# Row maxima of attention scores: even and unpaired scores taken by one VectorE instruction over two PSUM banks

### Which function is being tuned?

```python
h = maximum(layernorm(x), 0)                       # 1354 x 128
q = (h @ Wq.T).reshape(128, 1354, 8)               # 128 heads, 8 numbers for each query
k = (h @ Wk.T).reshape(128, 1354, 8)
v = (h @ Wv.T).reshape(128, 1354, 8)
a = einsum('dnh,dmh->dnm', q, k) * 128 ** -0.5
a = softmax(a + adj + adj, axis=2)                 # adj: 1354 x 1354
x = x + einsum('dnm,dmh->dnh', a, v).reshape(1354, 1024) @ Wo.T
```

### What does the change do?

The even scores and the unpaired scores of a tile now lie side by side in two neighbouring PSUM banks (932 columns, 842 in the lead-in). VectorE takes them in one instruction, which adds the relu differences, and zeros behind these, and keeps the maximum; its sums are written over the scores in PSUM. The buffer for the differences is lengthened from 512 to 932, and GpSimd sets its tail to zero. TensorE writes the scores of a tile with three matmuls in place of two (420, 422 and 90 columns, together as many as before), after the one semaphore that says that VectorE has taken the whole tile before; the unpaired scores are no longer written in the iteration of the differences, but in the one behind it, with the even scores. The step that joined a query's two partial maxima becomes a plain negation. The third part of the shifted scores now reads its operands from the other half of TensorE's rows.

```diff
@@ -256,14 +257,14 @@
         earlier_sb = sb("earlier_sb", [P, 2])
         ident = sb("ident", [P, P])
         wpair_sb = sb("wpair_sb", [P, H, D // 2])
-        diff = [sb(f"diff{b}", [P, LEAD_PAIRS]) for b in range(2)]
+        diff = [sb(f"diff{b}", [P, DIFFW]) for b in range(2)]
 
 
         q_ops = [sb(f"q_ops{b}", [P, PADN], F16) for b in range(3)]
         k_ops = [sb(f"k_ops{b}", [P, PADN], F16) for b in range(3)]
         pair_ops = [sb(f"pair_ops{b}", [P, LEAD_PAIRS], F16) for b in range(3)]
         v_sb = [sb(f"v_sb{b}", [P, TILES * VROW]) for b in range(2)]
-        part_max = [sb(f"part_max{b}", [P, TILES, 2]) for b in range(2)]
+        part_max = [sb(f"part_max{b}", [P, TILES]) for b in range(2)]
         neg_max = [sb(f"neg_max{b}", [P, TILES], F16) for b in range(2)]
         o_sb = sb("o_sb", [P, SUMW])
         o_edge = sb("o_edge", [VROW, EDGE])
@@ -310,9 +311,8 @@
         ops_loaded = [sem(f"ops_loaded{b}") for b in range(3)]
         v_loaded = [sem(f"v_loaded{b}") for b in range(2)]
         neg_max_placed = [sem(f"neg_max_placed{b}") for b in range(2)]
-        diff_ready, relu_ready = sem("diff_ready"), sem("relu_ready")
-        singles_ready, singles_maxed = sem("singles_ready"), sem("singles_maxed")
-        evens_ready, pairs_maxed = sem("evens_ready"), sem("pairs_maxed")
+        diff_ready, relu_ready, tail_zeroed = sem("diff_ready"), sem("relu_ready"), sem("tail_zeroed")
+        rest_ready, keys_maxed = sem("rest_ready"), sem("keys_maxed")
         neg_max_ready = sem("neg_max_ready")
         shifted_ready, exp_done = sem("shifted_ready"), sem("exp_done")
         first_ready, first_done = sem("first_ready"), sem("first_done")
@@ -351,7 +351,8 @@
 
             first = m <= TILES
             n, a = pairs_of(m), t_ps if first and m % 2 else s_ps
-            return (a[:, 0, 0:n], a[:, 1, 0:n], a[:, 2, 0:N - 2 * n]), 2 if first or m == TILES + 1 else 1
+            rest = a[:, 1:3, :].rearrange("p b c -> p (b c)")
+            return (a[:, 0, 0:n], rest), 2 if first or m == TILES + 1 else 1
 
         def pool_queries(h, i):
 
@@ -548,6 +549,8 @@
             pads = [buf[:, N:PADN] for buf in k_ops] + [buf[:].bitcast(F32) for buf in pair_ops] + [buf[:] for buf in v_sb + part_max]
             for part in pads:
                 nc.gpsimd.memset(part, 0.0).then_inc(pads_set, 1)
+            for buf in diff:
+                nc.gpsimd.memset(buf[:, LEAD_PAIRS:DIFFW], 0.0).then_inc(tail_zeroed, 1)
             pool.wait_ge(xt_ready, 1)
 
             tt, ts = nc.gpsimd.tensor_tensor, nc.gpsimd.tensor_scalar
@@ -604,8 +607,16 @@
                 pool.wait_ge(exp_done, c + 1)
                 part = probs_extra[A, t0:t1, :]
                 tt(part, part, adj[A, t0:t1, N - EXTRA:N], ALU.mult).then_inc(extra_probs, 1)
+            def zero_tail(m):
+
+                pool.wait_ge(keys_maxed, m + 1)
+                nc.gpsimd.memset(diff[m % 2][:, PAIRS:LEAD_PAIRS], 0.0).then_inc(tail_zeroed, 1)
+
+            zero_tail(len(FIRST_MAXIMA) - 2)
             for h in range(1, HEADS + 1):
                 for t in range(TILES):
+                    if (h, t) == (1, 1):
+                        zero_tail(len(FIRST_MAXIMA) - 1)
                     if t == V_TURN and h < HEADS:
                         weigh_v(h + 1)
                     pool.wait_ge(exp_done, parts_before(h) + 2 * t + 1)
@@ -749,7 +760,7 @@
                 act.wait_ge(diff_ready, m + 1)
                 if m >= 2:
 
-                    act.wait_ge(pairs_maxed, m - 1)
+                    act.wait_ge(keys_maxed, m - 1)
                 nc.scalar.activation(diff[m % 2][:, 0:pairs_of(m)], max_ps(m)[0][0], ACT.Relu).then_inc(relu_ready, 1)
 
 
@@ -1044,29 +1055,23 @@
                         next_maximum()
 
 
-            def single_maximum(h, s):
+            def key_maximum(h, s):
 
                 m = TURN[h, s]
-                dve.wait_ge(singles_ready, m + 1)
-                nc.vector.reduce_max(part_max[h % 2][:, s, 1:2], max_ps(m)[0][2], AX_X).then_inc(singles_maxed, 1)
-
-            def pair_maximum(h, s):
-
-                m = TURN[h, s]
-                dve.wait_ge(evens_ready, m + 1)
+                dve.wait_ge(rest_ready, m + 1)
                 dve.wait_ge(relu_ready, m + 1)
-
-                d = diff[m % 2][:, 0:pairs_of(m)]
-                nc.vector.tensor_tensor_reduce(out=d, in0=max_ps(m)[0][1], in1=d, scale=1.0, scalar=LOWEST, op0=ALU.add, op1=ALU.max,
-                                               accum_out=part_max[h % 2][:, s, 0:1]).then_inc(pairs_maxed, 1)
-
-            def join_parts(h):
+                dve.wait_ge(tail_zeroed, 2 + min(2, max(0, m + 1 - len(FIRST_MAXIMA))))
+
+                rest = max_ps(m)[0][1][:, 0:N - pairs_of(m)]
+                nc.vector.tensor_tensor_reduce(out=rest, in0=rest, in1=diff[m % 2][:, 0:N - pairs_of(m)], scale=1.0, scalar=LOWEST, op0=ALU.add, op1=ALU.max,
+                                               accum_out=part_max[h % 2][:, s:s + 1]).then_inc(keys_maxed, 1)
+
+            def negate_maxima(h):
                 b, n = h % 2, max_tiles(h)
-                dve.wait_ge(singles_maxed, TURN[h, n - 1] + 1)
-                dve.wait_ge(pairs_maxed, TURN[h, n - 1] + 1)
+                dve.wait_ge(keys_maxed, TURN[h, n - 1] + 1)
                 if h >= 2:
                     dve.wait_ge(neg_max_placed[b], placed_of(h - 2))
-                nc.vector.tensor_reduce(neg_max[b][:, 0:n], part_max[b][:, 0:n, :], AX_X, ALU.max, negate=True).then_inc(neg_max_ready, 1)
+                ts(neg_max[b][:, 0:n], part_max[b][:, 0:n], -1.0, None, ALU.mult).then_inc(neg_max_ready, 1)
 
             def side_product(h, t):
 
@@ -1119,8 +1124,7 @@
                 tt(y_rows[rows, i, :], mine_x[rows, i, :], y[rows, :], ALU.add).then_inc(y_added, 1)
 
             for u, (h, s) in enumerate(FIRST_MAXIMA[:1 + TILES]):
-                single_maximum(h, s)
-                pair_maximum(h, s)
+                key_maximum(h, s)
                 next_maximum()
 
                 if u == 1:
@@ -1130,36 +1134,26 @@
                     dve.wait_ge(top_turned, 1)
                     nc.vector.tensor_reduce(top_one[:], adj_ps[0:1, 0:ROWS], AX_X, ALU.min).then_inc(top_found, 1)
                 elif u == EXTRA_TURN:
-                    join_parts(0)
+                    negate_maxima(0)
                 elif u == 8:
                     dve.wait_ge(top_spread, 1)
                     ts(neg_top[:], adj_ps[:, P:P + 1], 2.0, None, ALU.mult).then_inc(neg_top_ready, 1)
-            join_parts(1)
-
-            def first_lead(first, last):
-                for h, s in FIRST_MAXIMA[first:last]:
-                    single_maximum(h, s)
-                    if (h, s) != FIRST_MAXIMA[-1]:
-                        pair_maximum(h, s)
-
-            first_lead(1 + TILES, 2 + TILES)
-
-            first_lead(2 + TILES, len(FIRST_MAXIMA))
+            negate_maxima(1)
+            for h, s in FIRST_MAXIMA[1 + TILES:-1]:
+                key_maximum(h, s)
             dve.wait_ge(e_ready, TILES)
 
             for h in range(1, HEADS + 1):
                 for i in range(TILES):
-                    ahead, pairs, before = after_tile(h, i), pairs_beside(h, i), tile_before(h, i)
+                    pairs, before = pairs_beside(h, i), tile_before(h, i)
                     if before:
                         third_product(*before)
                     if i == (LAG if h < HEADS else LAST_LAG) - 1:
                         copy_sums(h - 1)
-                    if ahead:
-                        single_maximum(*ahead)
                     if pairs:
-                        pair_maximum(*pairs)
+                        key_maximum(*pairs)
                         if pairs[1] == TILES - 1:
-                            join_parts(pairs[0])
+                            negate_maxima(pairs[0])
                     if (h, i) == (HEADS, TILES - 1):
                         side_product(h, i)
                     k = (h - 1) * TILES + i - QUIET
@@ -1297,7 +1291,7 @@
                 m = TURN[h, s]
                 if s == 0:
                     pe.wait_ge(ops_loaded[h % 3], ops_of(h))
-                (diff_ps, _, _), ago = max_ps(m)
+                (diff_ps, _), ago = max_ps(m)
                 if m >= ago:
                     pe.wait_ge(relu_ready, m - ago + 1)
                 else:
@@ -1306,23 +1300,21 @@
                     pe.wait_ge(high_done, 7 * (m + 1))
                 mm(diff_ps, max_queries(h, s, GROUPS[0]), pair_ops[h % 3][0:MAX_ROWS, 0:pairs_of(m)], start=True, stop=True).then_inc(diff_ready, 1)
 
-            def single_scores(h, s):
+            def rest_scores(h, s):
 
                 m = TURN[h, s]
-                (_, _, single_ps), ago = max_ps(m)
+                (_, rest), ago = max_ps(m)
                 if m >= ago:
-                    pe.wait_ge(singles_maxed, m - ago + 1)
+                    pe.wait_ge(keys_maxed, m - ago + 1)
+                n = pairs_of(m)
```

(29 more changed lines are left out.)

### Where does the old version spend its time?

One profiled execution on the slowest core, in us unless ns is written; L12 is line 12 of the kernel. 1 busy time (PEld: TensorE's weight loads), 2 busy tenths in 40 slices (PEclk: granted clock), 3 DMA queues, 4 the chain that ended last, 5 costly groups with the idle time before them and its releaser, 6 DMA issues. The chain is left out here.

```text
span 399.9 us, 9439 instructions; the slowest of 8 cores (399.4 to 399.9 us)
## 1 busy us (share of the span) xinstructions
PE 389.7 (97%) x3203; PEld 160.0 (40%) x3203; DVE 378.3 (95%) x937; ACT 367.3 (92%) x636; POOL 333.9 (83%) x276
## 2 busy tenths in 40 slices
PE   7999989999999999999999999999999999999997
PEld 3665924443333333333333333333333333333344
DVE  8797999899999999999999999999999999999783
ACT  6868897799999999999999999999999999998881
POOL 4021465699999999999999999999999999999991
PEclk9899999999999999999999999999999999999999
DMA  6999447401010101010101010101010101010100
GB/s 183 262 350 314 132 87 153 99 19 37 16 39 11 40 13 39 11 40 12 39 12 40 13 39 13 40 11 40 13 40 11 40 12 40 17 42 12 32 2 10
DMA packets 25469, 23.76 MB, mean 59 GB/s; under 512 B 18735, under 2 KB 21977, under 8 KB 24910
## 3 DMA queue, kind: packets, MB, share of 16 engines
q1 hardware_dynamic: 25422, 23.16, 22.3%
HBM read 19.55 MB, written 3.51 MB: 58 GB/s over the span
## 5 line engine op out<-in xcount | busy, mean ns | idle before, releaser
L613 POOL TENSOR_TENSOR ring<-ring,adj_sb 124x722 f32<-124x722 f32 x176 | 302.5, 1737 | 7.9 <-ACT ring L809 2.1
L809 ACT ACTIVATE ring<-t_ps 124x842 f32<-124x842 f32 (+1 forms) x176 | 146.6, 833 | 0.2 <-issue 0.2
L1372 PE MATMUL o_ps<-ring,v_sb 124*9 124x339 f32 (+4 forms) x1408 | 133.1, 450 | 1.1 <-DVE o_sb L1088 0.7
L1051 DVE TENSOR_REDUCE part_max<-s_ps 128x1 f32<-128x510 f32 (+1 forms) x171 | 114.2, 668 | 1.1 <-PE s_ps L1316 0.6
L1060 DVE CUSTOM_DVE_ANT_0 diff<-s_ps,diff 128x422 f32<-128x422 f32 (+1 forms) x171 | 101.3, 592 | 1.1 <-ACT diff L753 0.6
L1344 PE MATMUL t_ps<-q_ops,k_ops 64*128 64x512 f16 (+1 forms) x440 | 101.1, 380 | 0.5 <-ACT ring L809 0.2
L753 ACT ACTIVATE diff<-s_ps 128x422 f32<-128x422 f32 (+1 forms) x171 | 90.2, 528 | 6.6 <-PE s_ps L1307 2.6
L1316 PE MATMUL s_ps<-k_ops,q_ops 63*128 63x510 f16 (+1 forms) x171 | 71.9, 420 | 0.0
L1307 PE MATMUL s_ps<-pair_ops,q_ops 63*128 63x422 f16 (+1 forms) x171 | 66.6, 390 | 0.2 <-ACT diff L753 0.2
L1325 PE MATMUL s_ps<-k_ops,q_ops 63*128 63x422 f16 (+1 forms) x171 | 62.1, 363 | 0.8 <-DVE part_max L1060 0.6
L1081 DVE TENSOR_TENSOR ring<-t_ps,adj_sb 124x512 f32<-124x512 f32 x88 | 60.2, 684 | 1.9 <-ACT t_ps L814 1.9
(11 more groups left out here) (212 smaller groups left out, 353.8 us busy)
## 6 DMA issues: line engine op xcount, KB each, us to landing
adj_sb<-in_adj_t SPq DMA_DIRECT2D x2, 2708.0 KB, 22.8
k_ops<-k_split SPq DMA_DIRECT2D x68, 42.3 KB, 2.0
q_ops<-q_split SPq DMA_DIRECT2D x32, 84.6 KB, 2.5
adj_sb<-in_adj_t SPq DMA_DIRECT2D x1, 2031.0 KB, 33.2
ring<-in_wqk SPq DMA_DIRECT2D x1, 1024.0 KB, 18.4
ring<-in_adj_mine SPq DMA_DIRECT2D x1, 1001.0 KB, 12.4
v_sb<-v_rows SPq DMA_DIRECT2D x17, 47.6 KB
o_cols<-o_sb SPq DMA_DIRECT2D x45, 11.9 KB
```

What stands on the lines that cost most here:

```text
L613: tt(probs[t][A, cols], probs[t][A, cols], adj[A, t, cols], ALU.mult).then_inc(pool_probs, 1)
L809: nc.scalar.activation(probs[i][A, first:EDGES[2]], pair_ps[A, first:EDGES[2]], ACT.Exp, scale=SCALE).then_inc(exp_done, 1)
L1051: nc.vector.reduce_max(part_max[h % 2][:, s, 1:2], max_ps(m)[0][2], AX_X).then_inc(singles_maxed, 1)
L1372: ins = mm(o_ps[32 * c:32 * c + VROW, at:at + w], v_sb[b][0:ROWS, t * VROW:(t + 1) * VROW], probs[t][0:ROWS, c0:c0 + w], start=t == 0, sto ...
```

### How fast was the old version?

| | before |
|---|---|
| time, median of 3 runs | 401.99 us (401.95 to 402.05) |
| span of the profiled execution (slowest core) | 399.9 us |
| spans of the 8 cores | 399.4 to 399.9 us |
| TensorE matmul busy | 389.7 us (97%) |
| VectorE busy | 378.3 us (95%) |
| ScalarE busy | 367.3 us (92%) |
| GpSimd busy | 333.9 us (83%) |
| granted TensorE clock, mean | 0.996 to 1.000 |

### What happened to the run time?

The kernel now needs 1.6% more time.

| | before | after |
|---|---|---|
| time | 402.02 us (401.95 to 402.25) | 408.41 and 408.80 us |
| ratio after / before | | 1.0162, 95% interval 1.0146 to 1.0179 |
| span of the profiled execution, slowest core | 399.9 us | 407.0 us |
| median span of the 8 cores | 399.8 us | 405.0 us |
| VectorE busy, slowest core | 378.3 us, 937 instructions | 381.2 us, 760 instructions |

The kernel became 1.6% slower.

A forecast was written before the change was run, and what follows sets the result against it. VectorE was taken to bound the middle stage, GpSimd next: of 0.06 to 0.09 us saved per tile at most 0.06 counts, about half eaten, leaving 0.03 over some 160 tiles, 5 us off: 397.0 us, range 391.5 to 403.0.

The forecast's parts named there:

- Step 1: Middle stage: VectorE has the least room, 79.60 of 80 us busy; at most 0.06 us per tile of its saving reaches the end.
- Step 2: VectorE, each tile: the merged 932-element instruction takes 1.02 to 1.05 us where two took 1.11, 0.06 to 0.09 us off.
- Step 3: Merged VectorE instruction: writing its sums to PSUM and reading 932 instead of 422 SBUF elements costs nothing much.
- Step 4: TensorE: one more matmul of 90 columns and scores waiting for the whole instruction eat about half, leaving 0.03 us per tile.
- The rival that was named: That wait, the PE pair and merged instruction loop, delaying scores 0.03 us per tile over 160 tiles: 407 us; slower 0.20.
- 0.05 us per tile: VectorE, middle stage: copying the sums and joining the maxima cost about 0.05 us per tile over a head.
- Step 5: Outside the middle stage: the lead-in and the tail stay as they are.

### Why was the prediction wrong?

**The main cause.** The kernel became slower, from 402.0 to 408.6 us, because the change couples VectorE and TensorE more tightly than before. One instruction over both banks releases both only when all of it has ended; TensorE's score matmuls for the next tile wait for that, and ahead of the next tile's shifted scores they hold up everything behind them in TensorE's order. VectorE and TensorE then pass one set of banks back and forth in 1.73 us at the least, where a tile lasts 1.78 us. An instruction that VectorE has to fit in once a head no longer finds room. The copy of the sums (0.4 us) made its tile 0.15 us longer than before the change, and with one column copied in place of 339 this tile fell from 1.87 to 1.71 us. The other once-a-head instruction is the negation of the maxima, and there the change itself added a cost: a tensor_scalar on SBUF in place of a tensor_reduce ended only when GpSimd's running product ended. With the tensor_reduce put back, in the changed kernel with more filling matmuls in its lead-in, the time fell by 2.0 us, from 408.5 to 406.5 us, and the tile to 1.75 us, next to 1.74 before the change. With this, and with the merged instruction cut to 512 of 932 columns, a head of 11 tiles took 19.50 us, against 19.86 after the change and 19.57 before it. Over the 15 or so heads of the middle stage these two tiles make 4.4 us, and on core 1, which kept its clock, they are the whole loss: its span grew from 399.9 to 404.2 us. The span of the slowest core grew by 7.1 us (399.9 to 407.0); the rest of it arose ahead of the second head, 0.8 us as on the median core and some 2 us beside a low clock of that core alone.

**Step 1, that VectorE has the least room and that what is taken off it reaches the end: failed.** VectorE was busy 99.5% of the middle stage, but it set no pace. With VectorE relieved until it was idle for 13 of 80 us (the merged instruction on 512 columns, the tensor_reduce put back), two ordinary tiles took 3.54 us, as in the kernel before. The pace is read from the timeline of the kernel before, slowest core, from the end of one exponential at 201.09 us:

```profile
200.22 0.87 ACT L809 ACTIVATE ring<-t_ps 124x842 f32<-124x842 f32 x1
...
201.16 0.41 PE L1344 MATMUL t_ps<-q_ops,k_ops 64*128 64x512 f16 x2
...
201.50 0.28 PE L1357 MATMUL t_ps<-adj_sb,ident_half 124*128 124x120 f16 x2
...
201.71 0.76 PE L1372 MATMUL o_ps<-ring,v_sb 124*9 124x339 f32 x8
...
202.40 0.39 PE L1307 MATMUL s_ps<-pair_ops,q_ops 63*128 63x422 f16 x1
...
202.83 0.52 ACT L753 ACTIVATE diff<-s_ps 128x422 f32<-128x422 f32 x1
...
203.24 0.59 ACT L814 ACTIVATE t_ps<-t_ps 124x512 f32<-124x512 f32 x1
...
203.76 0.87 ACT L809 ACTIVATE ring<-t_ps 124x842 f32<-124x842 f32 x1
```

An exponential frees the banks; TensorE writes the next shifted scores, adds the adjacency, takes the weighted sums and forms the differences; ScalarE takes their relu, the third part and the next exponential but one, which ends at 204.63. This is 3.54 us for two tiles, almost without a gap, and neither VectorE nor GpSimd stands in it. TensorE waited 27.7 us in all for these exponentials from 80 to 360 us, and 3.9 us for VectorE's maxima. That this loop sets the pace was read from the trace and agrees with the run that freed VectorE; no run shortened the loop itself.

**Step 2, the cost of the merged instruction (1.02 to 1.05 us): right, at the upper end.** It costs 1.05 us from start to start. By the pace that the prediction gave (1.1 ns an element and 0.05 us fixed) 932 elements come to 1.08 us, so by these figures the saving was 0.03 to 0.04 us, not 0.06 to 0.09; 0.06 us was measured. That its end comes at 1.14 us, and that this end is what TensorE waits for, was not in the sum.

**Step 3, that the writes to PSUM and the 932 elements read from SBUF cost nothing: right.** GpSimd's products took 1737 ns before and 1736 ns after. On the same point the Trainium skill, page "SBUF — State Buffer", section "Who interferes with whom", says that an instruction of VectorE with at most one SBUF input, outside its two-port modes, does not contend with GpSimd; the traces agree, by these two numbers.

**Step 4, that the wait for the whole instruction eats about half of the gain: the size failed, and with it the sign.** There was no gain for it to eat. The rival that was named, this wait with the matmuls behind it at 0.03 us per tile and 407 us, had the mechanism. Measured over all tiles it is 4.4 us / 176 = 0.025 us, but not spread: it falls on two tiles a head, and about half of it belongs to the negation, so that its 407 us came near is in part luck.

**What was left out: the negation.** It was taken for part of 0.05 us per tile and its change of instruction was not looked at. The tensor_scalar took 0.30 us on 11 numbers a row, 0.89 us when it came earlier in GpSimd's product (with the merged instruction on 512 columns), and ended 0.03 us behind that product both times; as a tensor_reduce it took 0.17 us in every head. The same section of the Trainium skill says that a tensor_scalar may enter a two-port mode that contends with GpSimd, whichever starts first blocking the other, and that a tensor_reduce on this chip never does. The traces agree, in these lengths, and in the one negation that started 0.04 us ahead of a product and took 0.18 us.

**Step 5, that the lead-in stays as it is: failed.** The middle stage starts 0.8 us later, of which 0.4 us lie behind the first maximum, and TensorE's waits for maxima in the lead-in grew from 0.26 us to 0.79 and 0.57 us. On single cores the granted clock then fell to 1.2 GHz: 0.83 of full in the mean from 60 to 65 us, 0.53 from 75 to 80 us on the slowest core, which ended at 407.0 us where the median of the cores was 405.0 us. The first of these falls also stands in the kernel before, on core 6 (0.84 from 60 to 65 us, with waits of 0.26 us; its span was 399.7 us); the second stands in none of its cores. With more filling matmuls its trace shows neither, but the filling itself took 1.0 us, and the time was the same. The tail was unchanged: from the start of GpSimd's last product to the end 9.77 us in both.

**What stays open.** The two slow tiles explain 0.29 us a head by the traces; the runs gave back 0.11 us for the copy and 0.15 us for the negation when each was treated alone. What makes the 0.8 us by which the middle stage starts later, and why some cores lose their clock and others with the same waits do not, was not tried. Nor was a kernel in which TensorE's scores are again released bank by bank: that the later release couples the two engines is read from the traces, and the runs show it by taking away what runs into it.

### What carries over to other kernels?

An engine that is busy 99% of the time need not set the pace: follow the chain of starts over as many tiles as it takes to close (here two), and see whether the engine stands in it. When two instructions on separate buffers become one, write down the loop of writer and reader with the later release, and ask what else the reader does once in a while, since a loop with 0.05 us to spare per tile cannot take in 0.4 us. A small instruction that is replaced on the way is costed too, beside what runs on the neighbouring engine at that moment.

### What did the runs show of the hardware?

A tensor_scalar of 11 fp32 numbers a row from SBUF to SBUF that started while GpSimd ran a product ended 0.03 to 0.04 us behind it, in the 14 such cases on each core of the changed kernel: 0.28 to 0.34 us, and up to 0.90 us in the run in which it started earlier in the product. One that started 0.04 us ahead of a product took 0.18 us. The profile shows the hold as the instruction's own length, not as a wait. A tensor_reduce of the same numbers took 0.17 us.

In the lead-in of the changed kernel the granted clock of one core fell to 1.2 GHz twice (means of 0.57 from 58 to 62 us and 0.52 from 75 to 82 us), after waits of 0.79 and 0.57 us ahead of the first fall and of 0.20 and 0.29 us ahead of the second; core 1, with the same waits (0.79, 0.57, 0.21 and 0.28 us), kept 1.00 in both stretches.
